# A two-block graph network on one Trainium2 core: self loops taken off the matrix, 16-bit parts ahead of the transposes, and a VectorE stage without its loop

## The chip, the core and the metric

One Trainium2 chip, of which the kernel uses one core: TensorE (PE, with its weight loads as PEld), VectorE (DVE), ScalarE (ACT), GpSimd (POOL) and SyncE (SP), which issues all DMAs. The metric is the device time of one execution in microseconds; lower is better.

## What is computed

3125 nodes with 256 features, 50000 edges (src, dst). The first block is three graph convolutions, the second one convolution of another kind with a top-32 selection. Both end in a residual and a layer norm. Cut to its core:

```python
def gcn(x, W, b):                       # dinv = 1/sqrt(deg), deg counts the self loop
    xw = x @ W
    agg = segment_sum(xw[src] * (dinv[src] * dinv[dst])[:, None], dst, n)
    return agg + (dinv * dinv)[:, None] * xw + b

h  = relu(gcn(x, W1, b1))
h  = relu(gcn(h, W2, b2))
x1 = layernorm(x + gcn(h, W3, b3))
h_sparse = keep_top32(x1 @ W_neigh)     # per row, other entries 0
neigh = segment_sum(h_sparse[src], dst, n) / max(deg_edges, 1)[:, None]
out = layernorm(x1 + x1 @ W_self + neigh)
```

## The kernel before, in words

**Tiles and chunks.** The nodes are 25 tiles of 125 (`TR`). A chunk is a group of tiles whose results are summed together in PSUM: chunk 0 holds four tiles (1 to 4), chunk 1 holds one (tile 0), chunks 2 to 6 hold four each (`chunk`, L92). `chunks` (L341) runs a stage: chunks 0, 1 and 2 are written out (k = 0, 1, 2), chunks 3 to 6 are two turns of a hardware loop whose body holds an odd and an even chunk (k = 3 and 4).

**The matrix.** The first 210 us count the edges into a dense matrix AT (125 rows of a tile, 25 tiles, 3140 columns, fp16). Each layer multiplies AT with an operand X that lies in SBUF as two fp16 parts, a high one and a low one (value minus high). VectorE adds the identity to the 25 diagonal blocks of AT (`self_loops`, L838), since the convolutions of layers 1 to 3 have self loops. Layer 4 has none, so PE multiplies `minus16` (minus the identity, L741) with the chunk's own X tiles inside the sums of layer 4 (L1217 to L1223): 2 matmuls per tile, 50 in all.

**PE's order.** `aggregate` (L1203) sums one chunk over seven groups q = 0 to 6: one source tile in group 0, four in each other group, two parts for each, so in layers 3 and 4 a full chunk is 8 + 6 x 32 = 200 matmuls of 256 columns (L1197). After each group a hook `between(q)` may add other work, and PE does all of it in the order written. In layer 3, `tile_work` (L1319) is put between the groups of the *next* chunk: the transposes of the first two tiles of x1 (`transpose_x1`, L1296, a wait on `s_ln`) after group `at`, their products with W_self and W_neigh (`self_and_neighbour`, L1306, 6 matmuls of 512 columns a tile) and the transposes of the other two after group `at`+1, the other two products after `at`+2. For chunk 0 that is at = 0 and for chunk 1 at = 4, both inside the sums of chunk 2; for chunks 2 to 6 it is at = 2 of the chunk that follows (for chunk 6, of the first chunk of layer 4).

**The other engines in layer 3.** VectorE (`layer3`, L1008) normalises a chunk as soon as its sum is done: L986 adds the residual, L993 and L998 take mean and variance, L980 scales (this signals `s_ln`, a tile at a time). It subtracts for the low part of the transposed x1 (L1027), adds the product with W_self (L1020), and finds the 32 largest of each row in four rounds of L1051 and L1057, for two tiles at a time, ending with L1061. ScalarE copies the transposed x1 (L679), the neighbour row (L687) and the high part of the sparse row (L702). GpSimd (L584 to L598) does per chunk, in this order: `finish_rstd` (L573, L575, for a pair of tiles), `add_bias` of the next chunk's residual (L581, which waits for a load), and the low part of each sparse row (L597). For chunk 0 the order is `finish_rstd(0)`, `add_bias(1)`, `finish_rstd(1)`. SyncE loads the residual of chunk i+2 once the rows of chunk i are stored (L503 to L506).

**Layer 4** (L1349) begins with the sums of chunks 0, 1 and 2 over groups 0 to 5, then group 6 for each; chunks 3 to 6 run a pair of tiles at a time. VectorE and GpSimd normalise each result, SyncE stores it.

Of the kernel before, what the change touches and what calls it, by code (L numbers as in the profile page):

```python
# [31 lines left out]
D = 256  # L32
TR = 125
# [87 lines left out]
def gnn(nc, x, src, dst, w1, b1, w2, b2, w3, b3, wself, wneigh, out):  # L121
# [3 lines left out]
    def sem(name):  # L125
        return nc.alloc_semaphore(name)
# [21 lines left out]
    B3 = sb("B3", [128, D], F32)  # L148
    ident = sb("ident", [128, 128], F32)
    ident16 = sb("ident16", [128, TR], F16)  # L150
    minus16 = sb("minus16", [128, TR], F16)
    one16 = sb("one16", [128, 128], F16)
    zero32 = sb("zero32", [128, 1], F32)
    tabs = sb("tabs", [128, 8, NT], F32)
# [138 lines left out]
    s_mv = sem("mean_and_variance_ready")  # L293
    s_rs = sem("rstd_ready")
    s_ln = sem("normalised")
    s_tr = sem("x1_transposed")
    s_tc = sem("x1_transpose_high_copied")
    s_tl = sem("x1_transpose_low_copied")
# [3 lines left out]
    s_hn = sem("neighbour_copied")  # L302
    s_bs = sem("base_ready")
    s_bst = [sem(f"base_stored{i}") for i in range(2)]
    s_sp = sem("sparse_ready")
    s_wn = sem("neighbour_weights_loaded")
    s_topk = sem("topk_step_done")
# [62 lines left out]

    neigh_row = [St[0:TR, 10, :], St[0:TR, 13, :]]
    neigh_left = [St[0:TR, 11, :], St[0:TR, 12, :]]
    x1T = DG.bitcast(F16).rearrange("p (r a h n) -> p r a h n", r=2, a=2, h=2)

    def raw_slot(t):
# [7 lines left out]
    with nc.Block() as block:  # L383
# [142 lines left out]
        @block.gpsimd  # L526
        def _(pool):
            done = [0]

            def link(ins):  # L530

                done[0] += 1
                ins.then_inc(s_p, 1)
                pool.wait_ge(s_p, done[0])


            link(pool.memset(ident[:, :], 0.0))
            link(pool.affine_select(out=ident[:, :], in_=ident[:, :], compare_op=ALU.not_equal, fill=1.0,
                                    base=0, pattern=[[-1, 128]], channel_multiplier=1))
            pool.sem_inc(s_ident, 1)  # L540
            link(pool.iota(iota_s, pattern=[[1, NS]], base=0, channel_multiplier=0,
                           allow_small_or_imprecise_dtypes=True))
            link(pool.iota(gidx, pattern=[[128, GK]], base=0, channel_multiplier=1,
                           allow_small_or_imprecise_dtypes=True))
            for c, (base, up) in enumerate(((1, 2), (-1, -2), (0, 2))):
                link(pool.iota(places[:, c:c + 1], pattern=[[1, 1]], base=base, channel_multiplier=up,
                               allow_small_or_imprecise_dtypes=True))

            link(pool.memset(places[0:1, 1:2], HW - 1.0))
            pool.sem_inc(s_pc, 1)  # L550
            link(pool.iota(iota_key, pattern=[[1, KEYS]], base=1, channel_multiplier=0,
                           allow_small_or_imprecise_dtypes=True))
            link(pool.iota(iota_lo, pattern=[[1, TR], [0, LOS]], base=0, channel_multiplier=0,
                           allow_small_or_imprecise_dtypes=True))

            link(pool.memset(lohot[:, :, TR:128, :], 0.0))
            for c, (p0, p1) in enumerate(((0, 32), (32, 64), (64, 128))):
                link(pool.memset(lohot[p0:p1, :, TR + c:TR + c + 1, :], 1.0))
            pool.sem_inc(s_pc, 1)

            for a, b in POWERS:
                pool.wait_ge(s_degc, 1)
                pool.tensor_tensor(dinv[:, a:b], deg[:, a:b], mhalf[:, a:b], ALU.pow).then_inc(s_pow, 1)
            pool.wait_ge(s_degc, 2)
            pool.tensor_tensor(dinv[:, 0:NT:NT - 1], deg[:, 0:NT:NT - 1], mhalf[:, 0:NT:NT - 1],
                               ALU.pow).then_inc(s_pow, 1)

            def finish_rstd(nt, before):

                for h, (a, b) in enumerate(pairs(nt)):  # L570
                    pool.wait_ge(s_mv, before + h + 1)
                    pool.nop(nofuse=True)
                    pool.tensor_scalar(rstd[0:TR, a:b], mv[0:TR, a:b, 1], 1e-5, None, ALU.add).then_inc(s_p, 1)  # L573
                    pool.wait_ge(s_p, done[0] + before + h + 1)
                    pool.tensor_tensor(rstd[0:TR, a:b], rstd[0:TR, a:b], mhalf[:, a:b], ALU.pow).then_inc(s_rs, 1)  # L575

            def add_bias(i):

                nt = chunk(i)[1]
                pool.wait_ge(s_xr[i % 2], PER * (i // 2 + 1))  # L580
                pool.tensor_tensor(ring_slots(i, nt), ring_slots(i, nt),  # L581
                                   B3[0:TR, :].unsqueeze(1).broadcast_to([TR, nt, D]), ALU.add).then_inc(s_xb, 1)

            pool.wait_ge(s_wts, 16 * 6)  # L584
            add_bias(0)
            for i in range(NC):
                if i != 1:
                    finish_rstd(chunk(i)[1], pairs_before(i))
                if i + 1 < NC:
                    add_bias(i + 1)  # L590
                if i == 0:
                    finish_rstd(chunk(1)[1], pairs_before(1))
                for j in range(chunk(i)[1]):
                    o = first_of(i) + j
                    pool.wait_ge(s_ph, 2 * NT + o + 1)
                    hl = Xt[0:TR, chunk(i)[0] + j, :, :] if i == NC - 1 else last_parts[o % 2]
                    pool.tensor_tensor(hl[:, 1, :], neigh_row[o % 2], hl[:, 0, :],  # L597
                                       ALU.subtract).then_inc(s_pl, 1)  # L598

            def layer4(i, k):  # L600
                finish_rstd(chunk(i)[1], PAIRS + pairs_before(i))

            chunks(pool, layer4)

        @block.scalar
        def _(act):
# [66 lines left out]
            def layer3(i, k):  # L673
                nt = chunk(i)[1]

                def copy_transposed(j):
                    o = first_of(i) + j
                    act.wait_ge(s_tr, o + 1)
                    act.activation(x1T[:, slot2(k, j), 0, :, :], P[:, 4 + slot2(k, j), 0:2 * TR]  # L679
                                   .rearrange("p (h n) -> p h n", h=2), ACT.Copy).then_inc(s_tc, 1)  # L680
# [24 lines left out]
                for j in range(0, nt, 2):  # L705
                    if j == 0:
                        for jj in range(min(2, nt)):
                            copy_transposed(jj)
                    for jj in range(j, min(j + 2, nt)):
                        copy_neighbour(jj)  # L710
                    for jj in range(j + 2, min(j + 4, nt)):
                        copy_transposed(jj)
                    for jj in range(j, min(j + 2, nt)):
                        high_part(jj)
# [4 lines left out]
        def _(dve):  # L719
# [18 lines left out]
            dve.memset(zero32[:, :], 0.0).then_inc(s_dc, 1)  # L738

            dve.wait_ge(s_ident, 1)  # L740
            dve.tensor_scalar(minus16[:, :], ident[:, 0:TR], -1.0, None, ALU.mult)  # L741
            dve.tensor_copy(ident16[:, :], ident[:, 0:TR]).then_inc(s_diag, 1)
            dve.wait_ge(s_pc, 1)

# [316 lines left out]
                        dve.scalar_tensor_tensor(neigh_row[slot2(k, j)], neigh_left[j - j0], GONE,  # L1061
                                                 neigh_row[slot2(k, j)], ALU.is_le, ALU.mult).then_inc(s_sp, 1)

            chunks(dve, layer3)

            def layer4(i, k):
                def ready(h):
# [12 lines left out]
        def _(pe):  # L1080
# [122 lines left out]
            def aggregate(i, k, l, between, groups=range(NC), tiles=None):  # L1203
# [5 lines left out]
                for q in (q for q in order if q in groups):  # L1209
                    if k == 0 and l == 0:  # L1210
                        pass
                    elif k == 0 and q == NC - 1:
                        pe.wait_ge(s_ph, NT * l)
                        pe.wait_ge(s_pl, NT * l)
                    elif k == 0:
                        pe.wait_ge(s_re[q], PER * l)
                    if l == 3 and q == NC - 1:  # L1217

                        for j in range(*tiles):
                            for a in range(2):  # L1220
                                pe.matmul(P[0:TR, bank_of(kk, l) + j // 2, (j % 2) * D:(j % 2 + 1) * D],
                                          minus16[0:TR, :], X[0:TR, bass.ds((t0 + j) * 2 * D + a * D, D)],
                                          start=False, stop=False)  # L1223
                    last = agg_group(kk, l, t0, tiles, 0 if q == 0 else 4 * q - 3, 1 if q == 0 else CT,
                                     q == order[0], q == order[-1])
                    last.then_inc(s_used, 1)
                    between(q)
# [67 lines left out]

            def transpose_x1(i, k, j):  # L1296
                o = first_of(i) + j
                pe.wait_ge(s_ln, o + 1)
                if k or j >= 2:
                    pe.wait_ge(s_tl, o - 1)  # L1300
                for h in range(2):
                    last = pe.transpose(P[:, 4 + slot2(k, j), h * TR:(h + 1) * TR],  # L1302
                                        ring_tile(k, j)[:, 128 * h:128 * h + 128], ident[0:TR, 0:TR])
                last.then_inc(s_tr, 1)

            def self_and_neighbour(i, k, j):  # L1306
# [40 lines left out]
                aggregate(i, k, 2, between)  # L1347

            def layer4(i, k):  # L1349
                if k == 0:  # L1350

                    pe.wait_ge(s_aev, pairs_before(NC - 1))
# [39 lines left out]
```

## Time and profile before

| what | value |
|---|---|
| median of 3 runs | 871.02 us (870.34 to 873.27) |
| the profiled execution's own time | 869.89 us |
| its span, first to last instruction | 867.9 us |
| PE busy | 800.6 us, 92% |
| DVE busy | 457.3 us, 53% |
| ACT busy | 216.7 us, 25% |
| POOL busy | 65.8 us, 8% |
| granted TensorE clock, mean | 0.996 |

The profiled execution lies 1.13 us under the median, so sums are made against it and moved up by that much at the end. The stages by time from the span's start: counting to about 210 us, layer 1 to 400, layer 2 to 532, layer 3 to 711, layer 4 to 868. A busy PE is not by itself a bound: what matters in a stage is who waits for whom, and that is in the timeline of each engine ("idle before", and what ended it) and in the chain that ended last.

### The profile page before, as it was taken

To read this page: it belongs to the slowest core of one execution; us is meant where nothing else is said; L and a number is where in the kernel's file an instruction comes from. 1 tells how busy PE (TensorE), PEld (TensorE's weight loads), DVE (VectorE), ACT (ScalarE), POOL (GpSimd) and SP (SyncE) were. 2 spreads that over 40 slices of the span, in tenths; PEclk is the share of its full clock that TensorE was granted. 3 is DMA by queue.
4 is the path that set the end of the run, shared out by engine and by line. 5 is a ranking of instruction groups with operands and counts; after the bars stand their busy time and mean duration, and the time that the engine had idled before them with its cause. 6 is when DMAs were issued, how large, how long until landed. Compare 5 with 4: busy or idle time off the path is not lost.

```text
span 867.9 us, 15892 instructions
## 1 busy us (share of the span) xinstructions
PE 800.6 (92%) x5197; PEld 559.4 (64%) x5197; DVE 457.3 (53%) x1449; ACT 216.7 (25%) x320; POOL 65.8 (8%) x106
## 2 busy tenths in 40 slices
PE   4876788887999999999999999999999899999996
PEld 2443344444564555547455557998998898999996
DVE  6999999998722122223122112376867676243222
ACT  1799999853200110101000000111111111000000
POOL 2000000002000000000000000203122311011000
PEclk9999999999999999999999999999999999999999
DMA  7200000001000000140100024112111432133110
GB/s 162 60 2 1 0 2 1 1 6 18 25 25 6 24 24 24 53 95 1 30 24 9 16 77 95 31 31 79 48 55 48 119 77 61 36 78 96 38 34 24
DMA packets 38127, 35.51 MB, mean 41 GB/s; under 512 B 4021, under 2 KB 37990, under 8 KB 38065
## 3 DMA queue, kind: packets, MB, share of 16 engines
q1 hardware_dynamic: 38065, 34.72, 15.9%
q8 instruction: 35, 0.57, 0.3%
q14 instruction: 27, 0.22, 0.1%
HBM read 19.77 MB, written 14.46 MB: 39 GB/s over the span
## 4 chain that ended last, share of the span: by engine, by line
PE 68%; DVE 23%; issue 4%; ACT 3%; POOL 1%; SPq 0%; DVEq 0%; DMA 0%; ACTq 0%; POOLq 0%
PE P L1187 29%; PE P L1197 26%; DVE SX L815 13%; PE P L1260 4%; DVE lohot L812 4%; PE P L1314 3%; ACT AT L631 2%; PE P L1243 2%; PE P L1162 1%; DVE SX L1057 1%; PE P L1124 1%; DVE B L1051 1%; PE P L1302 1%; DVE SX L986 1%; DVE SX L1061 1%
## 5 line engine op out<-in xcount | busy, mean ns | idle before, releaser
L1197 PE MATMUL P<-SX,AT 125*125 125x256 f16 x2500 | 280.0, 273 | 1.1 <-DVE SX L986 1.1
L1197 PEld LDWEIGHTS P<-SX,AT 125*125 (+1 forms) x2500 | 275.4, 137 | 2.7 <-issue 1.4
L1187 PE MATMUL P<-AT,SX 125*128 (+2 forms) x1400 | 269.8, 352 | 2.1 <-DVE SX L853 2.1
L1187 PEld LDWEIGHTS P<-AT,SX 125*128 125x128 f16 x1400 | 127.5, 97 | 137.2 <-issue 2.5
L1162 PE MATMUL P<-SX,lohot 128*128 128x500 f16 x548 | 148.1, 399 | 37.4 <-DVE SX L815 19.2
L815 DVE TENSOR_SCALAR SX<-SX 128x500 f16<-128x500 f16 x548 | 148.8, 346 | 1.2 <-PE P L1162 0.9
L1162 PEld LDWEIGHTS P<-SX,lohot 128*128 128x128 f16 x548 | 76.4, 145 | 108.4 <-issue 90.0
L918 DVE SCALAR_TENSOR_TENSOR SX<-P,tabs,SX 125x256 f16<-125x256 f32 (+1 forms) x50 | 20.9, 477 | 129.3 <-ACT SX L661 129.3
L631 ACT ACTIVATE AT<-P 128x1000 f16<-128x1000 f32 x79 | 78.2, 990 | 32.1 <-PE P L1162 32.0
L661 ACT ACTIVATE SX<-P,tabs 125x256 f16<-125x256 f32 (+1 forms) x50 | 19.7, 474 | 243.5 <-PE P L1260 243.5
L636 ACT ACTIVATE P<-zero 128x1000 f32<-128x1000 f32 x75 | 75.5, 1007 | 6.9
L986 DVE SCALAR_TENSOR_TENSOR SX<-P,tabs,SX 125x256 f32<-125x256 f32 x50 | 21.8, 476 | 84.8 <-PE P L1197 76.5
L928 DVE TENSOR_SCALAR SX<-P 128x1000 f16<-128x1000 f32 (+1 forms) x14 | 15.2, 1089 | 68.7 <-PE P L1187 42.0
L812 DVE TENSOR_TENSOR lohot<-SX 128x1000 f16<-128x1000 f16 x69 | 46.6, 675 | 1.6 <-PE P L1162 1.4
L1051 DVE MAX8 B<-SX 125x8 f32<-125x256 f32 x100 | 37.5, 416 | 9.6 <-ACT SX L687 9.3
L581 POOL TENSOR_TENSOR SX<-SX,B 125x1024 f32<-125x1024 f32 (+1 forms) x7 | 14.8, 2115 | 341.2 <-DMA SX<-in_x 341.2
L1057 DVE MATCH_REPLACE8 SX<-B,SX 125x256 f32<-125x256 f32 x100 | 40.2, 410 | 0.0
L1314 PE MATMUL P<-W,DG 128*125 128x512 f16 x150 | 34.6, 379 | 1.0 <-DVE DG L1027 1.0
L702 ACT ACTIVATE SX<-SX 125x256 f16<-125x256 f32 (+1 forms) x25 | 9.6, 417 | 86.0 <-DVE SX L1061 86.0
L937 DVE TENSOR_TENSOR SX<-P,SX 128x1000 f16<-128x1000 f32 (+1 forms) x7 | 7.6, 1087 | 43.7 <-ACT SX L652 43.7
L980 DVE TENSOR_SCALAR SX<-SX,mv,rstd 125x256 f32<-125x256 f32 x50 | 20.8, 454 | 18.6 <-POOL rstd L575 18.6
L1314 PEld LDWEIGHTS P<-W,DG 128*125 128x125 f16 x150 | 20.0, 136 | 11.1 <-DVE DG L1027 1.2
(145 smaller groups left out, 375.4 us busy)
## 6 DMA issues: line engine op xcount, KB each, us to landing
SX<-xparts SPq DMA_DIRECT2D x15, 448.0 KB
SX<-in_x SPq DMA_DIRECT2D x12, 448.0 KB
xparts<-SX SPq DMA_DIRECT2D x10, 448.0 KB
base<-SX SPq DMA_DIRECT2D x25, 112.0 KB
SX<-base SPq DMA_DIRECT2D x6, 448.0 KB
out<-SX SPq DMA_DIRECT2D x12, 224.0 KB
xparts<-SX SPq DMA_DIRECT2D x23, 112.0 KB
SX<-xparts SPq DMA_DIRECT2D x15, 52.0 KB
```

The lines of the kernel that those rows point to most:

```text
L631: act.activation(ATw[:, :, HW - 1 - j:HW + j + 1:2 * j + 1, :].rearrange("p t b c -> p b t c"), P[:, b:b + 2, 0:KEYS].rearrange("p b (t c) ...
L636: act.activation(P[:, b:b + 2, 0:KEYS], zero32[:, :].unsqueeze(2).broadcast_to([128, 2, KEYS]), ACT.Copy).then_inc(s_free, 2)
L812: dve.tensor_tensor(lohot[:, s // LOS % LORING, 0:TR, :], iota_lo, steplo[:, s:s + LOS].unsqueeze(1).broadcast_to([128, TR, LOS]), ALU.is_ ...
L815: dve.tensor_scalar(keyhot[:, s % RING, :], iota_key, stepkey[:, s:s + 1], None, ALU.is_equal).then_inc(s_hots, 1)
L986: last = dve.scalar_tensor_tensor(ring_tile(k, j), P[0:TR, bank + j // 2, (j % 2) * D:(j % 2 + 1) * D], scale[:, bass.ds(t0 + j, 1)], ring ...
L1051: dve.max(top8[0:TR, v, r, :], row).then_inc(s_topk, 1)
L1057: dve.match_replace(neigh_left[v], top8[0:TR, v, r, :], row, GONE).then_inc(s_topk, 1)
L1162: pe.matmul(Pf[:, bass.ds(bank[s % LOADS], KEYS)], lohot[:, s // LOS % LORING, :, s % LOS], keyhot[:, s % RING, :], start=False, stop=True ...
L1187: last = pe.matmul(P[:, 2 * (k % 2) + h, 0:nt * TR], lhs, rhs, start=first and u == 0 and a == 0, stop=final and u == n - 1 and a == 1)
L1197: last = pe.matmul(P[0:TR, bank + j // 2, (j % 2) * D:(j % 2 + 1) * D], lhs, rhs, start=first and u == 0 and a == 0 and j % 2 == 0, stop=f ...
L1260: last = pe.matmul(P[0:TR, 6 + j // 2, (j % 2) * D:(j % 2 + 1) * D], hT[:, a, kt, j * TR:(j + 1) * TR], w, start=kt == 0 and (a, b) == PRO ...
L1314: last = pe.matmul(P[0:TR, 6 + slot2(k, j), :], x1T[:, slot2(k, j), a, h, :], W4p[h][b], start=h == 0 and (a, b) == PRODUCTS[0], stop=h == ...
```

## The change

GpSimd takes the identity off the diagonal blocks again, chunk by chunk, once layer 3 has summed the chunk (`take_off`), and the 50 matmuls with `minus16` are gone; PE waits for this at the start of a chunk of layer 4. The transposes of x1 no longer take the fp32 tile. ScalarE writes its high fp16 part (`high_x1`) and GpSimd the low one (`low_x1`), both into two SBUF slots that layer 1 left free, and PE sums two fp16 products with the identity in PSUM. VectorE's layer 3 is written out for all seven chunks instead of `chunks`.

```diff
-    minus16 = sb("minus16", [128, TR], F16)
+    s_lh = sem("x1_high_ready")
+    s_ll = sem("x1_low_ready")
+    s_off = sem("self_loops_taken_off")
+    x1p = [Xt[0:TR, NT + r, :, :] for r in range(2)]
@@ GpSimd
+            def take_off(i):
+                t0, nt = chunk(i)
+                pool.wait_ge(s_used, NC * (2 * NC + i + 1))
+                for t in range(t0, t0 + nt):
+                    d = ATt[0:TR, t, t * TR:(t + 1) * TR]
+                    last = pool.tensor_tensor(d, d, ident16[0:TR, :], ALU.subtract)
+                last.then_inc(s_off, 1)
+
+            def low_x1(i, j0):
+                for j in range(j0, min(j0 + 2, chunk(i)[1])):
+                    o = first_of(i) + j
+                    pool.wait_ge(s_lh, o + 1)
+                    x1 = ring_slots(i, chunk(i)[1])[:, j, :]
+                    pool.tensor_tensor(x1p[o % 2][:, 1, :], x1, x1p[o % 2][:, 0, :], ALU.subtract).then_inc(s_ll, 1)
+
             for i in range(NC):
                 if i != 1:
                     finish_rstd(chunk(i)[1], pairs_before(i))
-                if i + 1 < NC:
+                if i == 0:
+                    add_bias(1)
+                    finish_rstd(chunk(1)[1], pairs_before(1))
+                low_x1(i, 0)
+                if 0 < i < NC - 1:
                     add_bias(i + 1)
-                if i == 0:
-                    finish_rstd(chunk(1)[1], pairs_before(1))
+                low_x1(i, 2)
+                take_off(i)
                 for j in range(chunk(i)[1]):
                     o = first_of(i) + j
                     pool.wait_ge(s_ph, 2 * NT + o + 1)
@@ ScalarE, layer 3
+                def high_x1(j):
+                    o = first_of(i) + j
+                    act.wait_ge(s_ln, o + 1)
+                    if k or j >= 2:
+                        act.wait_ge(s_tr, o - 1)
+                    act.activation(x1p[slot2(k, j)][:, 0, :], ring_tile(k, j), ACT.Copy).then_inc(s_lh, 1)
                 for j in range(0, nt, 2):
                     if j == 0:
                         for jj in range(min(2, nt)):
+                            high_x1(jj)
+                        for jj in range(min(2, nt)):
                             copy_transposed(jj)
+                    for jj in range(j + 2, min(j + 4, nt)):
+                        high_x1(jj)
                     for jj in range(j, min(j + 2, nt)):
                         copy_neighbour(jj)
@@ VectorE
-            dve.tensor_scalar(minus16[:, :], ident[:, 0:TR], -1.0, None, ALU.mult)
-            chunks(dve, layer3)
+            for i in range(NC):
+                layer3(i, i if i < 3 else 3 + (i - 3) % 2)
@@ TensorE
-                    if l == 3 and q == NC - 1:
-                        for j in range(*tiles):
-                            for a in range(2):
-                                pe.matmul(P[0:TR, bank_of(kk, l) + j // 2, (j % 2) * D:(j % 2 + 1) * D],
-                                          minus16[0:TR, :], X[0:TR, bass.ds((t0 + j) * 2 * D + a * D, D)],
-                                          start=False, stop=False)
@@ transpose_x1
-                pe.wait_ge(s_ln, o + 1)
+                pe.wait_ge(s_ll, o + 1)
                 for h in range(2):
-                    last = pe.transpose(P[:, 4 + slot2(k, j), h * TR:(h + 1) * TR],
-                                        ring_tile(k, j)[:, 128 * h:128 * h + 128], ident[0:TR, 0:TR])
+                    for a in range(2):
+                        last = pe.matmul(P[:, 4 + slot2(k, j), h * TR:(h + 1) * TR],
+                                         x1p[slot2(k, j)][:, a, 128 * h:128 * h + 128], ident16[0:TR, :],
+                                         start=a == 0, stop=a == 1)
@@ layer4
+                if k < 3:
+                    pe.wait_ge(s_off, 3)
+                elif k == 3:
+                    pe.wait_ge(s_off, NC)
```

## Rows read from the trace of the kernel before

**Rows 1.** The page: the chain that ended last, shares of the span by engine.

```profile
PE 68%; DVE 23%; issue 4%; ACT 3%; POOL 1%; SPq 0%; DVEq 0%; DMA 0%; ACTq 0%; POOLq 0%
```

**Rows 2.** The chain in order of time, pieces of layers 2 to 4 (start, length).

```profile
410.00 1.76 PE P L1187 x32
...
562.67 0.43 PE P L1302 x4
563.09 3.49 PE P L1197 x32
...
630.03 3.49 PE P L1197 x32
...
690.44 4.74 PE P L1197 x32
...
719.91 3.49 PE P L1197 x32
...
758.92 0.87 PE P L1221 x8
...
858.72 0.44 PE P L1221 x4
```

**Rows 3.** Timeline of PE (start, length, what, idle before and its releaser).

```profile
582.52 0.38 PE L1302 MATMUL P<-ident,SX 125*128 125x125 f32 x2
...
587.35 1.51 PE L1314 MATMUL P<-W,DG 128*125 128x512 f16 x6 [0.96 <-DVE DG L1027]
...
601.13 0.75 PE L1302 MATMUL P<-ident,SX 125*128 125x125 f32 x4 [0.93 <-DVE SX L980]
...
689.39 1.05 PE L1302 MATMUL P<-ident,SX 125*128 125x125 f32 x4 [3.67 <-DVE SX L980]
...
769.87 5.34 PE L1197 MATMUL P<-SX,AT 125*125 125x256 f16 x47 [1.12 <-DVE SX L986]
```

**Rows 4.** Timeline of GpSimd (POOL) in layer 3.

```profile
564.27 0.58 POOL L575 TENSOR_TENSOR rstd<-rstd,tabs 125x1 f32<-125x1 f32 x1
...
586.31 1.29 POOL L597 TENSOR_TENSOR SX<-SX 125x256 f16<-125x256 f32 x2 [7.29 <-ACT SX L702]
594.25 2.35 POOL L581 TENSOR_TENSOR SX<-SX,B 125x1024 f32<-125x1024 f32 x1 [6.64 <-DMA SX<-in_x]
597.40 0.67 POOL L597 TENSOR_TENSOR SX<-SX 125x256 f16<-125x256 f32 x1 [0.81 <-ACT SX L702]
...
629.38 0.74 POOL L575 TENSOR_TENSOR rstd<-rstd,tabs 125x2 f32<-125x2 f32 x1
633.25 2.35 POOL L581 TENSOR_TENSOR SX<-SX,B 125x1024 f32<-125x1024 f32 x1 [3.13 <-DMA SX<-in_x]
...
690.13 2.34 POOL L581 TENSOR_TENSOR SX<-SX,B 125x1024 f32<-125x1024 f32 x1
```

**Rows 5.** Timeline of VectorE (DVE) in layer 3.

```profile
594.25 2.62 DVE L1061 SCALAR_TENSOR_TENSOR SX<-SX 125x256 f32<-125x256 f32 x1
...
597.70 0.75 DVE L993 BATCH_NORM_STATS2 stats<-SX 125x6 f32<-125x256 f32 x2
...
624.98 0.87 DVE L986 SCALAR_TENSOR_TENSOR SX<-P,tabs,SX 125x256 f32<-125x256 f32 x2
...
628.84 0.70 DVE L980 TENSOR_SCALAR SX<-SX,mv,rstd 125x256 f32<-125x256 f32 x2
...
653.09 0.87 DVE L986 SCALAR_TENSOR_TENSOR SX<-P,tabs,SX 125x256 f32<-125x256 f32 x2
...
685.02 0.88 DVE L986 SCALAR_TENSOR_TENSOR SX<-P,tabs,SX 125x256 f32<-125x256 f32 x2 [3.51 <-issue]
...
690.19 2.75 DVE L980 TENSOR_SCALAR SX<-SX,mv,rstd 125x256 f32<-125x256 f32 x2 [0.61 <-POOL rstd L575]
```

**Rows 6.** Timeline of ScalarE (ACT) in layer 3.

```profile
681.40 0.75 ACT L702 ACTIVATE SX<-SX 125x256 f32 x2 [6.51 <-DVE SX L1061]
```

**Rows 7.** Busy time by window (PE, PEld, DVE, ACT, POOL, granted clock, DMA share, GB/s).

```profile
690.30:692.60 2.30, 2.30 (x13) 2.30 (x12) 2.30 (x2) 0.52 (x2) 2.17 (x1) 0.50 1.14 267
```

## The prediction

> **What bounds the kernel now.** I read the page's chain first: PE holds 68% of it and VectorE 23% [rows 1], so PE is the bound in most stages, but not everywhere. Next the chain in order of time, to see where it leaves PE in the stages that the change touches (layers 3 and 4), and then the timeline of each engine there. In layer 4 nearly all is PE, and the 50 matmuls with the minus identity stand in the chain as pieces of their own, 0.44 for four [rows 2]. In layer 3 PE and VectorE turn round in step. Call T the start of a chunk's first L986, S the start of PE's group behind the chunk's first transposes. For chunk 3, T = 624.98 [rows 5] and S = 630.03 [rows 2]: 5.05 us. From S to the next T (653.09 [rows 5]) it is 23.06 us, and at T VectorE had no idle time, so it is VectorE's chain through the four top-8 rounds that ends a turn; the turn is 28.11 us. PE waits for x1 at chunk 2 (0.93) and at chunk 5 (3.67) [rows 3]. The second of these waits comes from 3.51 us in which VectorE stood idle on "issue", at the loop's back edge, ahead of 685.02 [rows 5]. So anything put between L980 and the transposes lengthens each turn.
>
> **Part 1, self loops.** 50 matmuls leave PE. Chunk 0's eight are 0.87 us [rows 2], after which PE waits anyway for VectorE's L986 (1.12 [rows 3]); the ten of chunks 1 and 2 only lengthen that wait, as VectorE's chain there starts at the end of chunk 0's sum. So 0.87 counts there. Chunks 3 to 6 have eight pairs of tiles, four matmuls each, 0.436 a pair [rows 2], PE's own path: 3.49. Together **-4.36 us**. The 25 subtractions on GpSimd: not in the trace. The nearest rows are its 256-column ones, 0.65 each [rows 4]; I take half, 0.35, with 0.1 and 0.65 as ends. Four lie behind the low parts of a chunk's last tiles and before L597, some 20 us after T; they end by T + 14.6 even at 0.65. That cover lasts, so nothing. PE's waits for them are long met: the last chunk is taken off by T + 11 or so, and chunk 3 of layer 4 starts some 50 us later. The removed constant at the start hides behind the load of the edges.
>
> **Part 2, the parts of x1.** On PE: four fp32 transposes (two tiles) took 0.43 [rows 2]. The nearest row for eight fp16 matmuls of 125 columns is layer 2's one-tile chunk, 32 in 1.76, 0.055 each [rows 2], so 0.44: nothing gained, nothing lost. The Trainium skill ("TensorE: Matmul & The Clock Gate", Back-to-back issue gap) gives about 81 ns for such a matmul in a stream with its weight load, by which 100 of them would cost an estimated 2.6 us more than by the row; the row of this kernel is that very form, and I go by it.
>
> Ahead of PE: ScalarE's copy is like L702 (0.42 for the first; a pair in 0.75 [rows 6]). It is ready at about T + 4.7, as the first L980 starts at T + 3.86 [rows 5]. GpSimd does the low part, 0.65 (L597, the same shape and kinds [rows 4]), but its queue holds the second pair's L575 first, which ends at 630.12, T + 5.14 [rows 4]. So low parts end at T + 5.79 and T + 6.44; PE starts the second tile 0.05 later and takes 0.22: S = T + 6.71 instead of T + 5.05. The price is **1.66 us a turn**, with chunks 2 to 6. At PE it is a wait: between S and the next transposes it has 200 matmuls of 3.49 / 32 = 0.109 [rows 2], 24 products of some 0.22 (six in 1.51, the end of the last included [rows 3]) and 0.43 for two tiles' transposes, 27.5 us, and the first low part is there 23.06 + 5.79 = 28.85 after S. Behind the two low parts stands `add_bias`, which waits for its load until 633.25 and ends at 635.60 [rows 4], T + 10.6; low parts of tiles 2 and 3 end by T + 11.9, and PE wants them behind a group and twelve products, S + 3.49 + 2.6 = T + 12.8. Covered by 0.9 us; without it, PE would wait.
>
> Chunk 0 is worse. GpSimd's new order puts `low_x1(0)` behind `finish_rstd(1)`, which ends at 564.85 [rows 4]. Low parts end at 566.15, S is 566.42 instead of 563.09 [rows 2]: **+3.33**.
>
> Chunk 1 is worst. Its low part stands on GpSimd behind all four L597 of chunk 0, the last of which ends at 587.60 [rows 4]. PE reaches these transposes at 582.52 and has group 5 (3.49) behind them before the products, which began at 587.35 [rows 3]. New: 587.60 + 3.33 + 0.66 = 591.59, the transposes to 591.86, group 5, products at 595.35: 8.00 late, so **+4.67** more. PE idles some 5.7 us there. After 3.67 us of idle time the granted clock was 0.50, the 1.2 GHz level [rows 3, 7], and 32 matmuls took 4.74 instead of 3.49 [rows 2]. I add **+1.25** once here. At chunk 0 the idle time is 3.05; the rows have 1.12 us without a fall and 3.67 with one, so 0 or 1.25, and I take 0, nearer neither but with no fall seen below 3.67. In the turns PE waits under 2 us: 0.
>
> Then forward. VectorE's last L1061 of chunk 1 started at 594.25 [rows 5]; now 594.25 + 9.25 = 603.50, and with some 0.4 for itself, as two such operations take 0.70 to 0.87 [rows 5], T(2) = 603.9. (Before, `add_bias(2)` at 594.25 [rows 4] held this L1061 for 2.2 us and T(2) with it; now it runs at about 598, during the top-8 rounds. Whether it holds those is not in the trace: 0 to 2.2, taken 0, as L993, which like them reads one SBUF tensor, took its usual 0.75 for two beside L597 [rows 4, 5].) S(2) = 610.6. Four turns of 6.71 + 23.06 = 29.77 give S(6) = 729.7; it was 719.91 [rows 2]: **+9.8**. Behind S(6) PE is the bound: VectorE's last rounds end 23.06 us after S and the last L597 under 3 us later, while PE wants them at 758.92 [rows 2], 39 us after S(6).
>
> **Part 3, the loop.** The 3.51 us pause and the slow clock behind it (1.25) are not in the turns I used, which are undisturbed ones, so their gain is already inside. Turns written out and turns in the loop are alike in VectorE otherwise. ScalarE keeps its loop: after L702 ends at 682.15 [rows 6], a back edge of up to 3.5 us ends within T + 4.3 of that chunk, just as L980 does; taken 0, up to 0.4.
>
> **Sum.** 9.8 - 4.36 = +5.4 us. 869.89 + 5.4 = 875.3 against the profiled run; the median lies 1.13 higher: **876.4 us**.
>
> **The port.** While GpSimd's 2.34 us `add_bias` ran from 690.13, L980 started at 690.19 needed 2.75 instead of 0.70 [rows 4, 5]: it was held. The third and fourth L980 now meet the low parts at T + 5.2, and I let GpSimd win, as it did there, because its next instruction stands right behind L575 while VectorE must hear of it; VectorE's loss of 1.3 us hides under PE's group (S + 3.49). The Trainium skill ("SBUF — State Buffer", SBUF: two separate sides) says that whichever starts first keeps the shared ports for the whole instruction and the other waits. That agrees here, and read the other way it makes the rival below.
>
> **Rivals.**
> (a) Slower still: L980 slips in ahead of or between the low parts, each turn 0.7 us longer, the five of chunks 2 to 6: +3.5, 879.9. For it: the first low part and L980 are freed by the same event. Against: GpSimd was first at 690.13.
> (b) Another 2 to 4 us: top-8 rounds held by `add_bias(2)` (2.2), a second clock fall (1.25), or VectorE's straight code pausing as the loop did (3.5): up to 880.
> (c) Faster: the extra steps are hidden. The place is the wait at each transpose; if low parts were there when PE comes, the change is 4.36 + 3.51 + 1.25 = 9.1 us of gain, 861.9. It decides as soon as all added waits together stay under some 12 us (what is gained, and the 2.2 and remainders around T(2)). Against: PE already waits or just arrives at chunks 2 to 6, and for chunks 0 and 1 GpSimd's order is plain in the code.
> (d) Milder: no clock fall, low parts quicker than 0.65 (spans on GpSimd are rough) or PE's transposes cheaper; one to four us less, about 873.
>
> **How the numbers follow.** Forecast 0.56 (873.8 to 878.5), (a) 0.08, (b) 0.09, (c) 0.14, (d) 0.13. A difference of 0.3% (2.6 us) is about what a measurement can tell from none. Faster: (c), 0.14. Within: (d) and a little of the forecast, 0.15. Slower: the rest, 0.71. The range, 871.0 to 880.5, leaves out (c) and a few hundredths above.
>
> **What would show it.** Timeline of PE: the fp16 matmuls in place of L1302 released by GpSimd, about 3 us idle at chunk 0, 5 to 6 at chunk 1, 1 to 2 in each turn; a granted clock of 0.50 behind chunk 1's. Turns of VectorE's L986 29.8 us apart and no pause of 3.5. In layer 4, pairs of tiles 10.92 apart instead of 11.35. It is wrong if PE waits for nothing at the transposes, if the turn stays at 28.1, or if chunk 1's products start within 5 us of where they did.

## The result

The changed kernel takes **883.58 us** (878.96 to 884.15, 4 runs) against 872.02 beside it: ratio 1.0122, 95% interval 1.0082 to 1.0162. It is slower, as forecast, but by 11.6 us where 5.4 were forecast, and outside the range. The profiled execution took 883.92 us with a span of 881.4; its mean granted clock is 0.985, against 0.996 before.

### The profile page after: what moved, and what is told of

Same layout as the page of the kernel before. It is cut to its first block, busy times and chain, and to the rows that moved or that the text cites. A ratio compares the mean times of both kernels' runs of the same rounds, so it can differ in the third digit from the quotient of the medians.

```text
span 881.4 us, 15779 instructions
## 1 busy us (share of the span) xinstructions
PE 804.0 (91%) x5197; PEld 559.5 (63%) x5197; DVE 456.9 (52%) x1448; ACT 225.6 (26%) x345; POOL 90.9 (10%) x156
## 4 chain that ended last, share of the span: by engine, by line
PE 60%; DVE 30%; issue 5%; POOL 3%; ACT 2%; SPq 0%; DVEq 0%; DMA 0%; ACTq 0%; POOLq 0%
PE P L1225 29%; PE P L1235 20%; DVE SX L851 14%; DVE lohot L848 4%; PE P L1291 4%; PE P L1347 2%; DVE SX L1093 2%; PE P L1274 2%; DVE B L1087 2%; DVE SX L1022 1%; PE P L1200 1%; DVE stats L1029 1%; POOL SX L604 1%; POOL SX L623 1%; PE P L1162 1%
## 5 line engine op out<-in xcount | busy, mean ns | idle before, releaser
L1235 PE MATMUL P<-SX,AT 125*125 125x256 f16 x2500 | 283.5, 276 | 2.2 <-DVE SX L1022 2.2
L1235 PEld LDWEIGHTS P<-SX,AT 125*125 (+1 forms) x2500 | 279.9, 139 | 3.8 <-issue 2.4
L1016 DVE TENSOR_SCALAR SX<-SX,mv,rstd 125x256 f32<-125x256 f32 x50 | 22.4, 488 | 18.6 <-POOL rstd L579 18.6
L1056 DVE SCALAR_TENSOR_TENSOR SX<-P,SX 125x256 f32<-125x256 f32 x25 | 10.0, 421 | 38.0 <-PE P L1347 38.0
```

Of the source, the lines that this page charges most:

```text
L1235: last = pe.matmul(P[0:TR, bank + j // 2, (j % 2) * D:(j % 2 + 1) * D], lhs, rhs, start=first and u == 0 and a == 0 and j % 2 == 0, stop=f ...
```

## The profile after

The chain of the page, for [rows 1]: PE has lost eight points, and VectorE and GpSimd have gained nine.

```profile
PE 60%; DVE 30%; issue 5%; POOL 3%; ACT 2%; SPq 0%; DVEq 0%; DMA 0%; ACTq 0%; POOLq 0%
```

Timeline of PE after, for [rows 3]. L1334 is the new transpose.

```profile
566.72 0.39 PE L1334 MATMUL P<-ident,SX 125*128 125x125 f16 x4 [2.86 <-POOL SX L604]
567.40 0.39 PE L1334 MATMUL P<-ident,SX 125*128 125x125 f16 x4 [0.28 <-POOL SX L604]
567.63 5.33 PE L1235 MATMUL P<-SX,AT 125*125 125x256 f16 x32
...
594.82 0.60 PE L1334 MATMUL P<-ident,SX 125*128 125x125 f16 x4 [5.75 <-POOL SX L604]
595.22 5.42 PE L1235 MATMUL P<-SX,AT 125*125 125x256 f16 x32
600.47 1.46 PE L1347 MATMUL P<-W,DG 128*125 128x512 f16 x6
...
614.46 3.66 PE L1235 MATMUL P<-SX,AT 125*125 125x256 f16 x32
...
643.44 0.39 PE L1334 MATMUL P<-ident,SX 125*128 125x125 f16 x4 [1.36 <-POOL SX L604]
...
703.63 0.39 PE L1334 MATMUL P<-ident,SX 125*128 125x125 f16 x4 [1.61 <-POOL SX L604]
...
704.46 5.33 PE L1235 MATMUL P<-SX,AT 125*125 125x256 f16 x32
...
736.05 3.66 PE L1235 MATMUL P<-SX,AT 125*125 125x256 f16 x32
```

Every first transpose now waits for GpSimd's low part (L604). Look at the 32 matmuls behind the waits: 3.66 us at chunk 2, but 5.33, 5.42 and 5.33 at chunks 0, 1 and 5 (the slow group of before had 4.74 in the chain [rows 2]). The clock says why (windows after; the columns are those of [rows 7]):

```profile
213.20:216.20 3.00, 3.00 (x9) 1.11 (x8) 2.96 (x8) 2.98 (x9) 1.26 (x1) 0.50 0.05 9
568.00:571.00 3.00, 3.00 (x17) 3.00 (x15) 0.42 (x1) 0.82 (x3) 2.41 (x6) 0.52 0.00 0
595.00:598.50 3.50, 3.50 (x20) 3.50 (x19) 0.42 (x1) 0.38 (x1) 0.00 (x0) 0.50 0.48 131
704.50:707.70 3.20, 3.20 (x19) 3.20 (x17) 0.81 (x2) 0.99 (x3) 1.51 (x1) 0.52 1.03 255
786.20:789.30 3.10, 3.10 (x18) 3.10 (x17) 0.41 (x1) 0.00 (x0) 0.65 (x2) 0.56 0.38 72
```

These are five slow spells, or falls of the clock, at about 1.2 GHz, where the profile of before has one ([rows 7]); both kernels have another in their last 5 us, which is left out of all counts here. Each of the five goes with a wait of PE: 2.10 us (the start of layer 1), 2.86, 5.75, 1.61, and 2.21 (chunk 3 of layer 4). The first of them is not the change's: PE waits the same 2.10 us in every kernel of this case, and the clock was down at this place in nine of the twelve profiled executions. That of the kernel before is one of the three without it; its mean clock of 0.996 is above that of each of the 35 other executions of this kernel timed beside the experiments (0.990 to 0.994).

GpSimd after, for [rows 4], at chunk 3, and VectorE, for [rows 5], from chunk 2 to chunk 4:

```profile
641.94 0.74 POOL L579 TENSOR_TENSOR rstd<-rstd,tabs 125x2 f32<-125x2 f32 x1
642.65 1.34 POOL L604 TENSOR_TENSOR SX<-SX 125x256 f16<-125x256 f32 x2
645.51 2.35 POOL L585 TENSOR_TENSOR SX<-SX,B 125x1024 f32<-125x1024 f32 x1 [1.52 <-DMA SX<-in_x]
647.81 1.30 POOL L604 TENSOR_TENSOR SX<-SX 125x256 f16<-125x256 f32 x2
649.07 1.47 POOL L595 TENSOR_TENSOR AT<-AT,ident 125x125 f16<-125x125 f16 x4
```

```profile
607.68 0.87 DVE L1022 SCALAR_TENSOR_TENSOR SX<-P,tabs,SX 125x256 f32<-125x256 f32 x2
...
637.57 0.87 DVE L1022 SCALAR_TENSOR_TENSOR SX<-P,tabs,SX 125x256 f32<-125x256 f32 x2
...
642.71 1.42 DVE L1016 TENSOR_SCALAR SX<-SX,mv,rstd 125x256 f32<-125x256 f32 x2 [0.61 <-POOL rstd L579]
...
667.62 0.87 DVE L1022 SCALAR_TENSOR_TENSOR SX<-P,tabs,SX 125x256 f32<-125x256 f32 x2
```

The low parts start the moment L579 ends; `add_bias` and the low parts of tiles 2 and 3 follow, done at 649.11, ahead of PE's next transposes at 650.36. Two turns are 637.57 - 607.68 = 29.89 and 667.62 - 637.57 = 30.05 us. The two L1016 needed 1.42 us instead of 0.73: each began just behind the start of a low part and ended only after it, in 0.75 us instead of 0.41, while GpSimd's two low parts lost 0.04 together (1.34 instead of 1.30).

## The experiments

The 11.6 us had three possible sources: the work itself (which part?), the order of the queues, and the clock. Each kernel has 4 to 11 runs, and stands against the kernel before on its own chip. The kernel before took 870.36 to 871.45 us there, so the ratios are the fair comparison between experiments; a ratio of 0.001 is 0.9 us. Where I give two numbers, the first is by the ratios and the other by the medians.

**Each part alone.** e1 has `take_off`, no minus matmuls and PE's waits on `s_off`; e2 has only the parts of x1; e3 only the written-out loop; e4 has parts 1 and 3. For e3 the whole edit is:

```diff
-            chunks(dve, layer3)
+            for i in range(NC):
+                layer3(i, i if i < 3 else 3 + (i - 3) % 2)
```

and e1 adds to the kernel before, besides what it removes:

```diff
                     finish_rstd(chunk(1)[1], pairs_before(1))
+                take_off(i)
                 for j in range(chunk(i)[1]):
```

> Part 1 alone on the kernel before (self loops taken off by GpSimd, the 50 minus-identity matmuls gone). My theory: 4.4 us less than before (0.995 of it), PE pairs of layer 4 10.92 us apart. Rival (GpSimd's subtractions or PE's new waits disturb layer 3): no gain, or slower, with a turn of layer 3 above 28.1 us.

> Part 2 alone on the kernel before (x1's 16-bit parts ahead of fp16 products with the identity; the minus-identity matmuls and VectorE's loop stay). My theory: all of the loss is here, so it is slower than the whole change by what parts 1 and 3 give, some 8 us: 889 to 893 us, 1.02 of before or more. Rival (part 3's straight code or part 1 costs too): near the whole change, 883 or less.

> Part 3 alone on the kernel before (VectorE's layer 3 written out). My theory: the 3.5 us pause at the loop's back edge goes, and the slow clock behind it with 1.25 to 1.8 us: 867 us, 0.994 to 0.995 of before. Rival (straight code pauses as the loop did, for its instructions): no change, with a pause of 3 us somewhere in VectorE's timeline of layer 3.

> Parts 1 and 3 without part 2. My theory: the gains add, 8 to 9.5 us less than before, 863 us, 0.990 of it: a kernel that beats both. Rival (the gains hide each other, since layer 3 and 4 overlap at chunk 6): 867 us.

| kernel | median us | ratio to before | 95% interval |
|---|---|---|---|
| e1, part 1 | 866.15 | 0.9953 | 0.9940 to 0.9967 |
| e2, part 2 | 888.96 | 1.0211 | 1.0197 to 1.0225 |
| e3, part 3 | 866.04 | 0.9950 | 0.9936 to 0.9963 |
| e4, parts 1 and 3 | 861.96 | 0.9898 | 0.9883 to 0.9913 |
| the whole, again (e9) | 883.60 | 1.0129 | 1.0106 to 1.0152 |

By the ratios part 1 gains 4.1 us, part 3 4.4, both together 8.9: they add. Part 2 alone costs 18.4 us. The rivals of these runs fall: in e4, with straight code and the subtractions both in, the turns between VectorE's L986 of one chunk and the next take 28.05 to 28.31 us, for 28.11 before (e3 has one of 28.61). In e2 the loop's pause and the low parts stand one behind the other at chunk 5, where PE waits 5.02 us:

```profile
705.59 1.20 PE L1330 MATMUL P<-ident,SX 125*128 125x125 f16 x8 [5.02 <-POOL SX L594]
```

The granted clock was down for some 6.5 us there. In e3 VectorE's first L986 of chunk 5 comes with no pause, right behind L1061:

```profile
682.43 0.75 DVE L1061 SCALAR_TENSOR_TENSOR SX<-SX 125x256 f32<-125x256 f32 x2
683.10 0.87 DVE L986 SCALAR_TENSOR_TENSOR SX<-P,tabs,SX 125x256 f32<-125x256 f32 x2
```

> The whole change once more, beside the others on one chip. The predicted shift without slow clock spells would be 875; with one fall for each of the waits that showed one (chunks 0, 1, 5 of layer 3, chunk 3 of layer 4), 882 to 884 us. If falls at the short waits (1.6 and 2.2 us) are chance, its runs spread by multiples of 1.8 us.

Its five runs: 883.57, 883.60, 878.92, 884.39, 884.33. One of them lacks 5 us, as one of the first four did (878.96, mean clock 0.990 instead of 0.985 to 0.987). That fits a few falls missing, without proving it.

**The clock by itself.** e5 is the whole change, with PE busy while it waits. The matmuls added write a PSUM bank that the next products start anew; nobody reads them.

```diff
             def transpose_x1(i, k, j):
                 o = first_of(i) + j
+                if j == 0:
+                    if k:
+                        pe.wait_ge(s_bs, o - 1)
+                        pe.wait_ge(s_hn, o - 1)
+                    for _ in range({0: 48, 1: 96, 2: 4}.get(k, 22)):
+                        pe.matmul(P[0:TR, 6 + slot2(k, j), 0:TR], ident16[0:TR, :], ident16[0:TR, :],
+                                  start=True, stop=True)
```

> The whole change, but PE does matmuls whose result nobody reads while it waits for the first low part of a chunk: 48 of 125 columns at chunk 0, 96 at chunk 1, 4 at chunk 2, 22 at the others, 0.055 us each, a little less than each wait lasts; nothing else is moved. Theory of the clock (idle time of PE costs a second time, by a granted clock of 0.50 behind it, 1.8 us a fall): the falls behind chunks 0, 1 and 5 of layer 3 are gone, 3.6 to 5.4 us less than the whole change, 878 to 880 us. Rival (the waits alone make up the loss, slow spells are chance or come anyway): the same time as the whole change or up to 1 us more.

876.97 us, ratio 1.0073 (1.0059 to 1.0087): 4.9 to 6.6 us less than the whole change, with 236 matmuls more. By the ratio that is within the 3.6 to 5.4 expected. PE in e5 at chunks 0 and 1, L1334 being the added matmuls:

```profile
563.71 2.96 PE L1334 MATMUL P<-ident 125*125 125x125 f16 x48
566.75 0.39 PE L1341 MATMUL P<-ident,SX 125*128 125x125 f16 x4
567.43 0.39 PE L1341 MATMUL P<-ident,SX 125*128 125x125 f16 x4 [0.28 <-POOL SX L604]
567.66 3.66 PE L1235 MATMUL P<-SX,AT 125*125 125x256 f16 x32
...
587.26 5.76 PE L1334 MATMUL P<-ident 125*125 125x125 f16 x96
593.20 0.39 PE L1341 MATMUL P<-ident,SX 125*128 125x125 f16 x4 [0.17 <-POOL SX L604]
593.43 3.66 PE L1235 MATMUL P<-SX,AT 125*125 125x256 f16 x32
```

The transposes of chunk 0 start when they did (566.75 for 566.72), but the group behind them takes 3.66 us, not 5.33. So the same waits, without idle time, have no slow spell behind them: the second price of a wait is shown. In this execution the clock also stayed up behind the unfilled wait of 2.21 us in layer 4, where it fell in the seven other profiled executions that have a wait of 2.2 us there. A wait of one length brings a fall in some executions and not in others.

**The queues' order.** e6 moves low parts ahead in GpSimd's order at the first two chunks, and ScalarE's copy for chunk 1 with them.

```diff
                 if i != 1:
                     finish_rstd(chunk(i)[1], pairs_before(i))
+                if i != 1:
+                    low_x1(i, 0)
                 if i == 0:
                     add_bias(1)
                     finish_rstd(chunk(1)[1], pairs_before(1))
-                low_x1(i, 0)
...
                 low_x1(i, 2)
+                if i == 0:
+                    low_x1(1, 0)
                 take_off(i)
```

> The whole change with GpSimd's and ScalarE's order mended at the first two chunks: chunk 0's low parts ahead of add_bias(1) and finish_rstd(1), chunk 1's low part ahead of chunk 0's sparse rows. My theory: the waits of 2.9 and 5.8 us at PE go (to about 1 and 0), two falls of the clock with them, and VectorE's L986 of chunk 2 is again held by the late residual (2.1 us back): 8 to 9 us less than the whole change, 874 to 876 us, still slower than before by the longer turns. Rival (the longer turns make up the loss, chunks 0 and 1 are hidden behind the residual's load anyway): within 3 us of the whole change.

875.76 us, ratio 1.0069 (1.0055 to 1.0082): 5.2 to 7.8 us less than the whole change, less than the 8 to 9 expected. The waits of 2.86 and 5.75 are gone from PE's timeline; 0.33 and 1.50 us ahead of the products are left. But at chunk 2, where PE had waited 0.27 us, it now waits 2.25, and the 32 matmuls behind take 5.10 us: of two falls that went, one came back here. The other waits of the turns remain, e.g. at chunk 5:

```profile
603.68 0.39 PE L1339 MATMUL P<-ident,SX 125*128 125x125 f16 x4 [2.25 <-POOL SX L604]
604.35 0.60 PE L1339 MATMUL P<-ident,SX 125*128 125x125 f16 x4 [0.28 <-POOL SX L604]
604.74 5.10 PE L1240 MATMUL P<-SX,AT 125*125 125x256 f16 x32
...
695.34 0.39 PE L1339 MATMUL P<-ident,SX 125*128 125x125 f16 x4 [1.61 <-POOL SX L604]
695.95 0.39 PE L1339 MATMUL P<-ident,SX 125*128 125x125 f16 x4 [0.21 <-POOL SX L604]
696.17 5.33 PE L1240 MATMUL P<-SX,AT 125*125 125x256 f16 x32
```

e7 is e6 with e5's matmuls ahead of chunks 2 to 6 (none at chunks 0 and 1).

> The kernel with the mended order, and PE busy with 22 unread matmuls (4 at chunk 2, none at chunks 0 and 1) while it waits for the low parts. Theory of the clock: if any fall is left behind the waits of 1.4 to 1.6 us in the turns, it goes: 0 to 2 us less than the mended order alone. Rival (a wait under 2 us costs nothing more): the same time.

873.09 us, ratio 1.0032 (1.0020 to 1.0044), 3.2 to 2.7 us less than e6, more than the 0 to 2 us that I had allowed: short waits can cost twice as well. Of this the profiles show 1.67 us, the fall at chunk 5 that e6 has and e7 has not; where the rest comes from is not shown. The profiled execution, at 877.54 the slowest of e7's runs, still has a fall behind chunk 2's wait of 1.97 us, where four matmuls filled little, one behind the unfilled 2.20 us of layer 4, and one of 10 us that began at 209.2, while PE was at work, ahead of the wait at the start of layer 1.

**The price of a turn.** e8 is e6 with the low parts on VectorE: GpSimd's `low_x1` goes, and behind the first pair's L980

```diff
+                    if low and h == 0 and i != 1:
+                        for j in range(a, b):
+                            low_x1(i, k, j)
```

where VectorE's `low_x1` is the same subtraction; those of tiles 2 and 3 follow the subtractions for the transposed tiles 0 and 1.

> The kernel with the mended order, but VectorE instead of GpSimd makes the low parts of x1, right behind the first pair's L980 (tiles 0 and 1), and behind the subtractions for the transposed tiles 0 and 1 (tiles 2 and 3). Theory of the queue (the turn is longer because the low parts stand behind GpSimd's second L575 and take 0.65 us each): S at T + 5.8 instead of T + 6.8, a turn of 28.9 us instead of 29.9, five times 1.0: 4 to 5 us less than the mended order, 870 to 872 us. Rival (the port: VectorE's L980 and GpSimd's operations get in each other's way; or any work on VectorE lengthens its chain by as much): no gain over the mended order.

867.71 us, ratio 0.9961 (0.9949 to 0.9973, 11 runs): 9.4 to 8.1 us less than e6, and 0.4% faster than before. Its VectorE in chunk 3's turn (L1013 is the L980 of before, L1000 the low part):

```profile
630.18 0.87 DVE L1022 SCALAR_TENSOR_TENSOR SX<-P,tabs,SX 125x256 f32<-125x256 f32 x2
...
634.01 0.70 DVE L1013 TENSOR_SCALAR SX<-SX,mv,rstd 125x256 f32<-125x256 f32 x2
634.95 0.76 DVE L1000 TENSOR_TENSOR SX<-SX 125x256 f16<-125x256 f32 x2 [0.24 <-ACT SX L697]
635.62 0.73 DVE L1013 TENSOR_SCALAR SX<-SX,mv,rstd 125x256 f32<-125x256 f32 x2
...
659.40 0.87 DVE L1022 SCALAR_TENSOR_TENSOR SX<-P,tabs,SX 125x256 f32<-125x256 f32 x2
```

The first two low parts fit into the time in which VectorE waits for the second `rstd`; the turn is 659.40 - 630.18 = 29.22 us, for 30.05 with GpSimd and 28.20 without low parts (e4). The direction is as expected, the size is not. In the two profiled executions the four turns from chunk 2 to chunk 6 took 123.25 us in e6 and 118.17 in e8. Of these 5.1 us, 3.4 is the shorter turn, and 1.67 a fall behind chunk 5's wait, 1.61 us in e6 and 1.14 in e8. The profiled executions account for no more than that and some 0.6 us at chunk 6. e8's was its slowest (871.04, mean clock 0.990), and others at 866.6 had 0.996, so the rest is probably falls too; that is not shown.

**The version that beats both.** e10 is e4 and 36 unread matmuls ahead of chunk 3 of layer 4, where taking the minus matmuls away has lengthened PE's wait from 1.12 to 2.2 us.

> Parts 1 and 3, and 36 unread matmuls of 125 columns (2.0 us) in PE's wait of 2.2 us ahead of chunk 3 of layer 4. Theory of the clock: the slow spell behind that wait is gone, 1.8 us less than parts 1 and 3 alone where it fell: 860 us, 0.988 of before. Rival: no difference to parts 1 and 3 (0.990).

861.22 us, ratio 0.9882 (0.9867 to 0.9897), against 0.9898 (0.9883 to 0.9913) for e4. The intervals overlap; by time alone the difference is not shown. The windows of the two show the cause at work, e4 first:

```profile
765.00:768.50 3.50, 3.50 (x19) 3.50 (x18) 0.50 (x2) 0.00 (x0) 0.81 (x2) 0.51 0.43 91
```

```profile
766.00:769.00 3.00, 3.00 (x30) 3.00 (x29) 0.31 (x1) 0.00 (x0) 0.00 (x0) 1.00 0.56 143
```

## Why the prediction was wrong in size

**Right.** The sign, and the places.

- GpSimd's order at chunk 0: PE's wait there was 2.86 us, for 3.05, and S is 4.70 later (567.63 for 562.93 by the timelines), of which 1.20 is from the start; so 3.50, for 3.33 predicted.
- Chunk 1: products at 600.47 for 587.35. The predicted 8.00, the 1.20 and two slow spells (1.67, 1.93) make 12.8 of the 13.1.
- `add_bias` and the low parts of tiles 2 and 3 stayed covered. fp16 transposes cost what fp32 ones did (0.60 for eight with the last one's end, 0.59 for four before).
- The subtractions took 0.37 us each for 0.35. The 50 matmuls: e1 measured 4.1 for 4.36, and pairs of tiles in layer 4 came 10.92 us apart. The loop: e3 4.4, for 3.51 and a slow spell of 1.25.

**The step that failed** is the clock's: "At chunk 0 the idle time is 3.05 ... so 0 or 1.25, and I take 0", and "In the turns PE waits under 2 us: 0". The term was one fall of 1.25 us. The profile has falls with 2.86, 5.75, 1.61 and 2.21 us of idle time, at 1.67 us each (1.93 at chunk 1, transposes included), and one at the start, which with a start 0.49 us earlier shifts everything by 1.20 (layer 3 begins at 532.91 for 531.71). Those not in the sum: 1.20 + 1.67 + 0.68 + 1.67 + 1.7 = 6.9 of the 8.6 us between 875.3 and 883.92. The rest is the turns (four took 121.66 us for 119.08; 0.9 without the fall), 0.3 at T(2), and 0.5 between span and own time.

The 1.20 of the start belongs to the comparison with this one profile and not to the change, as the profile of before is one of the few without that fall. Between the medians the miss is 883.58 - 876.4 = 7.2 us, of which the three falls and the 0.68 make 5.7, the turns 0.9 and T(2) 0.3.

Three things went wrong inside the step. In place of a threshold between 1.12 and 3.67 us, which I read out of two rows, the clock fell with 2.86, 2.21 and 1.61 us, and e5 and e7 show that time comes back where waits of such lengths are filled. The price was too low: I took 1.25 from the group alone, while the four transposes ahead of it took 1.05 us instead of 0.75 [rows 3], so that this fall cost some 1.55. And the wait of layer 4 was left out: the prediction says itself that "the ten of chunks 1 and 2 only lengthen that wait", ten matmuls at 0.109 us turn 1.12 into 2.21, and this wait stands nowhere in the clock's term.

A smaller size was off too: a turn took 29.89 to 30.14 us for 29.77, without the fall at chunk 5, as against 28.05 to 28.31 in e4, which has no low parts. The price of the low parts was some 1.85 us a turn, for 1.66.

The profile of before could not have settled it: the same wait of 2.10 us at its start had the clock at 1.00, one draw of something that came out the other way in most executions.

**The rivals.** (a), L980 ahead of the low parts, did not come: GpSimd was first each time and lost 0.04 us. The Trainium skill ("SBUF — State Buffer", SBUF: two separate sides) has it that whichever starts first keeps the shared ports for its instruction and the other waits; the trace agrees, as each L1016 ended only after the low part it had begun behind (0.75 us for 0.41). (b) named a second fall as one of its sources, and that source is the one that came; its top-8 rounds held by `add_bias(2)` are not: in the changed kernel `add_bias(2)` ended as the rounds began, but in e5 they overlap, and the rounds keep their usual 0.43 and 0.41 us. GpSimd first, then VectorE, in e5:

```profile
598.86 2.35 POOL L585 TENSOR_TENSOR SX<-SX,B 125x1024 f32<-125x1024 f32 x1 [5.72 <-DMA SX<-in_x]
```

```profile
599.37 0.43 DVE L1087 MAX8 B<-SX 125x8 f32<-125x256 f32 x1 [0.52 <-ACT SX L720]
599.90 0.09 DVE L1093 MATCH_VALUE_LOAD SX<-B,SX 125x8 f32 x1
599.98 0.41 DVE L1093 MATCH_REPLACE8 SX<-B,SX 125x256 f32<-125x256 f32 x1
```

(c) fell: PE waited at every first transpose, and e2 puts the whole loss on part 2. (d) fell with the falls that came, and with low parts of 0.65 to 0.67 us, as long as forecast.

## What to carry to other kernels

When two engines turn round in step, price an added operation by where its result stands in the queue that makes it: the same subtraction cost some 1.85 us a turn behind GpSimd's other work, 5.8 us of PE's time once behind another chunk's, and 1.0 us a turn on VectorE, in part in a gap it had anyway. Count every wait that a change gives a matrix engine twice, once for itself and once, as a chance, for a slow spell behind it (1.7 us here), waits of 1.6 to 2.3 us too; where a wait can't be removed, matmuls that nobody reads can fill it. And split a change that has several parts before judging it: here two parts gave 9 us and the third took 18 away.

## What the runs showed that I had not expected

- The length of a wait did not settle whether the clock fell. In the profiled executions it fell with 1.61 us at chunk 5 in three of three (the changed kernel, e6, e9), and never with 1.57 to 1.59 us at chunk 4 (those three and e2) or with the 1.65 us or so that all twelve have in layer 1, at 240. With 2.2 us at chunk 3 of layer 4 it fell in seven of eight. What decides besides the length is not shown.
- The same kernel's executions differ by a few falls: 878.92 to 884.39 us for the changed kernel, whose mean clock was 0.985 to 0.992. But with as many waits e6 stayed within 875.62 to 876.99.
- The back edge of VectorE's loop, whose body holds two chunks of layer 3, came with a pause of 3.51 us and a fall behind it, and without the loop both were gone (e3, 4.4 us less). The body written out seven times cost at most some 0.2 us a turn (28.31 for 28.11 in e4; 0.5 in one turn of e3).
- An `add_bias` of 2.35 us on GpSimd held VectorE's two L980, one L1061 and, in e8, the two subtractions of SBUF tensors, to 2.75, 2.62 and 2.75 us. Top-8 rounds were not held (0.43 and 0.41, above), nor was an operation that reads PSUM and one SBUF tensor: L1020 beside `add_bias` at 634.86, before, took its usual 0.42.
